# Value products with V as the weights, divided probabilities, three V buffers and new orders in six attention layers

### What is the reference?

```python
# x: (4, 512, 128); HEADS = 16, DIM_HEAD = 64, WINDOW = 32, INNER = 1024
def attn_layer(x, Wqkv, qs, ksc, Wo):
    q, k, v = jnp.split(x @ Wqkv, 3, -1)
    q, k, v = (sh(q), sh(k), sh(v))               # (b, heads, n, 64)
    q, k = l2norm(q) * qs, l2norm(k) * ksc
    q = q * cos * scale + rotate_half(q) * sin * scale
    k = k * cos * inv + rotate_half(k) * sin * inv
    return local_attention(q, k, v).transpose(0, 2, 1, 3).reshape(b, n, INNER) @ Wo

def local_attention(q, k, v):                     # windows of 32 rows
    # each window looks at itself and the window before it: 64 keys
    sim = jnp.einsum('bhwie,bhwje->bhwij', bq, bk2) * QK_SCALE
    attn = jax.nn.softmax(jnp.where(mask, -jnp.finfo(sim.dtype).max, sim), -1)
    return jnp.einsum('bhwij,bhwje->bhwie', attn, bv2)

for i in range(DEPTH):                            # DEPTH = 6
    x = attn_layer(shift_tokens(x), Wqkv[i], q_scale[i], k_scale[i], Wo[i]) + x
    x = ffn_layer(shift_tokens(x), ln_g[i], ln_b[i], W1[i], b1[i], W2[i], b2[i]) + x
```

### What was edited?

In a value product V becomes the weights (64 keys by 64 columns of a head) and the probabilities move (64 keys by 32 rows), so that attended values come out with the head's columns on partitions. The transposes of the attended values (`turn_o`) and VectorE's `take_attended` go; `divide` multiplies the probabilities in place by the inverse sums, and `turn_p` waits for it. `copy_o` copies the products straight to `oT`, whose pairs are now split by head parity; the output weights then lie as the product wants them and come in one DMA instead of four. V has three buffers instead of two. Banks are assigned anew (`ROOM`), the value products and their copies come one period later, and the steps of each engine stand in a new order.

```diff
@@ -79,15 +80,14 @@
         eps = sb("eps", [P, SEQT])
         qT = sb("qT", [P, PAIRS, P])
         kT = sb("kT", [P, PAIRS, W + SEQ])
-        v = sb("v", [P, 2, 2, PAIRS * DH])
+        v = sb("v", [P, 3, 2, PAIRS * DH])
         vwin = sb("vwin", [P, 2, WT, PAIRS * DH])
         probs = sb("probs", [P, 2, PAIRS, 2, W2])
         smax = sb("smax", [P, 2, PAIRS])
         rsum = sb("rsum", [P, PAIRS, 2])
         rinv = sb("rinv", [P, PAIRS, 2])
         pT = sb("pT", [P, PAIRS, P])
-        attended = sb("attended", [P, PAIRS, 2, DH])
-        oT = sb("oT", [P, PAIRS, P])
+        oT = sb("oT", [P, 2, PAIRS // 2, P])
         stats = sb("stats", [P, SEQT, 2, 6])
         meanvar = sb("meanvar", [P, SEQT, 2])
         rstd = sb("rstd", [P, SEQT])
@@ -104,18 +104,18 @@
         names = ("cleared loaded ready weights placed0 placed1 tail0 tail1 x_turned xT_copied "
                  "q_made q_squared q_rotated q_added q_summed q_roped q_turned qT_copied "
                  "k_made k_squared k_rotated k_added k_summed k_roped k_turned kT_copied clamped newtoned rnorm_made "
-                 "v_made v_copied scored maxed scores_taken exped p_turned p_copied p_summed rinv_made o_summed o_copied "
-                 "o_turned oT_copied y_made y_added stats_made b2_added var_made var_eps rstd_made ropes_made "
+                 "v_made v_copied scored maxed scores_taken exped p_turned p_copied p_summed rinv_made p_normed o_summed "
+                 "oT_copied y_made y_added stats_made b2_added var_made var_eps rstd_made ropes_made "
                  "offset_made xn_made xn_turned xnT_copied shifted h_made gelu_made h_ready f_made x_done").split()
         s = {n: ctx.enter_context(nc.semaphore("l_" + n)) for n in names}
         placed, tail = (s["placed0"], s["placed1"]), (s["tail0"], s["tail1"])
-        PLACED, TAIL, LOADS = 14 * 16, 2 * 16, 11 * 16
+        PLACED, TAIL, LOADS = 14 * 16, 2 * 16, 8 * 16
         CLEARED = 3
 
 
-        ROOM = {"XS": 4, "K": 0, "V": 1, "PT": 2, "Y": 3, "H0": 2, "H1": 1, "H2": 0, "O": 2, "QT": 1, "KT": 0, "Q": 1, "S": 2, "XN": 4, "OT": 0, "XT": 3, "F": 4}
+        ROOM = {"K": 0, "QT": 1, "XT": 4, "H0": 2, "H1": 1, "H2": 0, "O": 2, "XS": 3, "F": 3, "KT": 1, "V": 0, "S": 2, "Q": 1, "PT": 0, "XN": 3, "Y": 4}
         FREED = {"Q": ("q_squared",), "K": ("k_squared",), "V": ("v_copied",), "QT": ("qT_copied",),
-                 "KT": ("kT_copied",), "S": ("scores_taken",), "PT": ("p_copied",), "O": ("o_copied",), "OT": ("oT_copied",),
+                 "KT": ("kT_copied",), "S": ("scores_taken",), "PT": ("p_copied",), "O": ("oT_copied",),
                  "H": ("gelu_made", "h_ready"), "XT": ("xT_copied",), "XN": ("xnT_copied",), "XS": ("xn_made",), "Y": ("y_added",),
                  "F": ("x_done",)}
 
@@ -156,10 +156,7 @@
                 at_least(sp, s["x_done"], BATCH * (layer - 1))
                 loads = [(wqkv[:, p, :], w["wqkv"][layer]), (w1[:, p, :], w["w1"][layer]), (w2[:, p, :, :], w["w2"][layer]),
                          (b1[:, p, :], w["b1"][layer]), (ln[:, p, :], w["ln"][layer]), (b2[:, p, :], w["b2"][layer]),
-                         (qkscale[:, p, :, :], w["qk"][layer])]
-                for a in range(2):
-                    for r in range(2):
-                        loads.append((wo[r * DH:(r + 1) * DH, p, a::2, :], w["wo"][layer][a * DH:(a + 1) * DH, r::2, :]))
+                         (qkscale[:, p, :, :], w["qk"][layer]), (wo[:, p, :, :], w["wo"][layer])]
                 for dst, src in loads:
                     sp.dma_start(dst, src).then_inc(s["weights"], 16)
 
@@ -169,10 +166,10 @@
                     sp.wait_ge(s["v_copied"], t + 1)
                     at_least(sp, s["o_summed"], t - 1)
                     for r in range(2):
-                        sp.dma_start(vwin[W2 * r:W2 * r + W, p, 0, :], v[P - W:P, 1 - p, r, :]).then_inc(tail[p], 16)
+                        sp.dma_start(vwin[W2 * r:W2 * r + W, p, 0, :], v[P - W:P, (t + 2) % 3, r, :]).then_inc(tail[p], 16)
                     for win in range(WT):
                         for r in range(2):
-                            rows = v[W * win:W * win + W, p, r, :]
+                            rows = v[W * win:W * win + W, t % 3, r, :]
                             sp.dma_start(vwin[W2 * r + W:W2 * r + W2, p, win, :], rows).then_inc(placed[p], 16)
                             if win + 1 < WT:
                                 sp.dma_start(vwin[W2 * r:W2 * r + W, p, win + 1, :], rows).then_inc(placed[p], 16)
@@ -290,15 +287,15 @@
             make_ropes(0)
             for n in PERIODS:
                 step, g = n % SEQT, n // SEQT
-                if step == 1:
-                    deviations(g - 2)
-                if step == 2:
-                    add_b2(g - 2)
-                add(0, n - 2)
-                add(1, n - 2)
                 norms(n - 2)
                 scale(0, n - 2)
                 scale(1, n - 2)
+                if step == 1:
+                    add_b2(g - 2)
+                add(0, n - 1)
+                add(1, n - 1)
+                if step == 0:
+                    deviations(g - 2)
                 if n >= 0 and n % (SEQT * BATCH) == 13:
                     make_ropes(n // (SEQT * BATCH) + 1)
 
@@ -341,13 +338,13 @@
 
             def copy_v(t):
                 if live(t):
-                    p = t % 2
                     act.wait_ge(s["v_made"], t + 1)
-                    at_least(act, placed[p], PLACED * (t // 2))
-                    at_least(act, tail[1 - p], TAIL * ((t + 1) // 2))
-                    if t == 1:
+
+                    at_least(act, placed[(t + 1) % 2], PLACED * ((t - 1) // 2))
+                    at_least(act, tail[t % 2], TAIL * (t // 2))
+                    if t == 2:
                         act.wait_ge(s["cleared"], CLEARED)
-                    nc.scalar.copy(v[:, p, :, :].rearrange("p r (j e) -> p j r e", e=DH),
+                    nc.scalar.copy(v[:, t % 3, :, :].rearrange("p r (j e) -> p j r e", e=DH),
                                    ring[:, room("V"), :, :].rearrange("p b (j r e) -> p (b j) r e", r=2, e=DH)
                                    ).then_inc(s["v_copied"], 1)
 
@@ -366,10 +363,10 @@
 
             def copy_o(t):
                 if live(t):
-                    act.wait_ge(s["o_turned"], t + 1)
+                    act.wait_ge(s["o_summed"], t + 1)
                     at_least(act, s["y_made"], t)
-                    nc.scalar.copy(oT[:, :, :].rearrange("p a b -> p (a b)"),
-                                   ring[:, room("OT"), :, :].rearrange("p b c -> p (b c)")).then_inc(s["oT_copied"], 1)
+                    nc.scalar.copy(oT[:, :, :, :].rearrange("p r m c -> p (r m c)"),
+                                   ring[:, room("O"), :, :].rearrange("p b c -> p (b c)")).then_inc(s["oT_copied"], 1)
 
             def copy_xn(g):
                 if lives(g):
@@ -399,22 +396,23 @@
 
             for n in PERIODS:
                 step, g = n % SEQT, n // SEQT
-                copy_q(n - 2)
-                copy_k(n - 2)
                 if step == 0:
                     normalise(g - 2)
+                copy_p(n - 3)
+                if step == 0:
                     copy_xn(g - 2)
-                copy_o(n - 3)
                 square(0, n)
                 exps(n - 2)
-                copy_x(n + 1)
-                copy_v(n)
-                copy_p(n - 2)
+                copy_q(n - 1)
                 square(1, n)
                 if step == 0:
                     gelus(g - 2, 0)
                     gelus(g - 2, 1)
                     gelus(g - 2, 2)
+                copy_k(n - 1)
+                copy_o(n - 3)
+                copy_x(n + 2)
+                copy_v(n)
 
         @block.tensor
         def _(pe):
@@ -491,7 +489,7 @@
 
             def turn_p(t):
                 if live(t):
-                    pe.wait_ge(s["exped"], t + 1)
+                    pe.wait_ge(s["p_normed"], t + 1)
                     out = take("PT", t).rearrange("p b c -> p (b c)")
                     for j in range(PAIRS):
                         last = nc.tensor.transpose(out[:, j * P:(j + 1) * P],
@@ -507,31 +505,24 @@
                         pe.wait_ge(tail[p], TAIL * (t // 2 + 1))
                         take("O", t)
                     out = view("O")
-                    for j in range(half * PAIRS // 2, (half + 1) * PAIRS // 2):
+                    for m in range(half * PAIRS // 4, (half + 1) * PAIRS // 4):
                         for win in range(WT):
                             for r in range(2):
-                                rows = slice(r * DH, (r + 1) * DH)
-                                last = nc.tensor.matmul(out[W * win:W * win + W, r, j * DH:(j + 1) * DH],
-                                                        pT[rows, j, W * win:W * win + W],
-                                                        vwin[rows, p, win, j * DH:(j + 1) * DH], start=True, stop=True)
```

(77 more changed lines are left out.)

### What does the profiler show before the change?

The page is one execution under the profiler, slowest core; times in us unless marked ns, Lnnn a source line. Parts: engine busy times, 40 slices in busy tenths (PEclk is TensorE's granted clock), DMA queues, the critical chain, the costliest instruction groups (busy, mean ns, idle before and its releaser), DMA issues. The chain is left out here.

```text
span 2271.6 us, 85945 instructions
## 1 busy us (share of the span) xinstructions
PE 2067.2 (91%) x36531; PEld 1395.7 (61%) x36531; DVE 1474.9 (65%) x2264; ACT 1267.0 (56%) x1844; POOL 1424.2 (63%) x2297
## 2 busy tenths in 40 slices
PE   3788888865999999999999999999999999999995
PEld 2355555543666766666666676666766667666664
DVE  4144444444777877767777677777777777777762
ACT  2466676622555555555555555555655656555652
POOL 1144444437777867777677686677776777767670
PEclk9699999987999999999999999999999999999997
DMA  1899999923224322243222332224222242222220
GB/s 50 252 335 353 340 350 333 326 72 102 72 61 106 75 59 61 60 106 73 59 59 61 104 74 60 59 62 108 71 60 62 60 109 68 63 62 61 63 62 19
DMA packets 124954, 260.62 MB, mean 115 GB/s; under 512 B 29300, under 2 KB 40224, under 8 KB 123808
## 3 DMA queue, kind: packets, MB, share of 16 engines
q1 hardware_dynamic: 107168, 188.03, 30.1%
q10 hardware_dynamic: 17408, 67.11, 9.1%
HBM read 86.08 MB, written 68.29 MB: 68 GB/s over the span
## 5 line engine op out<-in xcount | busy, mean ns | idle before, releaser
L238 POOL TENSOR_TENSOR roped<-turned 128x512 f32<-128x512 f32 x384 | 475.8, 1274 | 334.2 <-PE ring L460 328.7
L450 PE MATMUL ring<-wqkv,xT 128*128 128x512 f32 x1152 | 544.0, 608 | 14.8 <-ACT oT L371 9.9
L617 DVE TENSOR_TENSOR turned<-ring,ropes 128x1024 f32<-128x1024 f32 x384 | 449.6, 1213 | 71.2 <-PE ring L450 71.0
L273 POOL TENSOR_TENSOR roped<-roped,rnorm 128x1024 f32<-128x1024 f32 x192 | 361.3, 1903 | 7.6
L1048 POOL TENSOR_SCALAR less<-less,lowest 128x512 f32<-128x512 f32 x256 | 174.4, 692 | 287.1 <-DVE lowest L1024 287.1
L450 PEld LDWEIGHTS ring<-wqkv,xT 128*128 128x128 f32 x1152 | 205.4, 190 | 217.7 <-issue 202.4
L1024 DVE CUSTOM_DVE_ANT_0 less<-ps_b,shifted 128x512 f32<-128x512 f32 x256 | 166.7, 689 | 254.6 <-PE ps_b L962 125.8
L371 ACT COPY oT<-ring 128x1024 f32<-128x1024 f32 x96 | 97.2, 1012 | 294.7 <-PE ring L525 292.8
L662 DVE TENSOR_TENSOR attended<-ring,rinv 128x1024 f32<-128x1024 f32 x96 | 117.6, 1225 | 208.1 <-PE ring L514 208.1
L626 DVE TENSOR_REDUCE ss<-squares 128x16 f32<-128x1024 f32 x192 | 228.7, 1191 | 2.7 <-ACT squares L312 2.6
L962 PE MATMUL ps_b<-posm,qvT 32*128 32x512 f32 x512 | 158.9, 693 | 68.3 <-DVE lowest L1024 49.5
(11 more groups left out here) (123 smaller groups left out, 3438.2 us busy)
## 6 DMA issues: line engine op xcount, KB each, us to landing
vwin<-v SPq DMA_DIRECT2D x1536, 64.0 KB, 2.0
scratch_w<-wrows SPq DMA_DIRECT2D x64, 1026.0 KB, 10.7
shifted<-scratch_w ACTq DMA_DIRECT2D x64, 1024.0 KB, 12.0
wqkv<-in_l_wqkv SPq DMA_DIRECT2D x6, 1536.0 KB
wo<-in_l_wo SPq DMA_DIRECT2D x24, 128.0 KB
w<-in_l_w SPq DMA_DIRECT2D x6, 342.0 KB
w<-in_l_w SPq DMA_DIRECT2D x6, 171.0 KB
out_dram<-x SPq DMA_DIRECT2D x1, 1024.0 KB, 5.1
```

Source lines behind the costliest of these rows:

```text
L238: nc.gpsimd.tensor_tensor(halves[2][:, :, side, :], halves[0][:, :, side, :], halves[1][:, :, 1 - side, :], ALU.add).then_inc(s[name + "_a ...
L273: nc.gpsimd.tensor_tensor(whole, whole, norm, ALU.mult).then_inc(s[name + "_roped"], 1)
L450: last = nc.tensor.matmul(out[:, half, :], xT[:, t % SEQT * P:(t % SEQT + 1) * P], wqkv[:, layer_of(t), at + half * 512:at + (half + 1) * ...
L617: ins = nc.vector.tensor_tensor(turned[:, n, part, :].rearrange("p (h d) -> p h d", d=DH), heads, table, ALU.mult)
```

### What were the times without the change?

| | before |
|---|---|
| median of 3 | 2282.76 us |
| profiled execution | 2273.64 us |
| its span | 2271.6 us |
| PE (TensorE matmul) busy | 2067.2 us (91%) |
| DVE (VectorE) busy | 1474.9 us (65%) |
| POOL (GpSimd) busy | 1424.2 us (63%) |
| ACT (ScalarE) busy | 1267.0 us (56%) |

### What was expected?

TensorE was taken to bound the layers, at 18 us a tile; 2283 us less 105 us for the transposes, with value products unchanged and waits about cancelling, gave 2178 us. Predicted: 2175 us, between 2100 and 2235.

### Did it help?

Run time went down by 3.1%.

The changed kernel takes 2209.95 us (four executions, 2206.75 to 2212.61) against 2282.64 us for the kernel before beside it: ratio 0.9686, 95% interval 0.9656 to 0.9715, faster by 72.7 us. The prediction was 2175 us with a range of 2100 to 2235.

What follows compares the result with a forecast made beforehand.

Steps and rivals of the forecast that it cites:

- The sign and the limit: In the layers TensorE, busy 390.85 of 400 us, sets the pace; chance of faster 0.87, no difference 0.04, slower 0.09.
- The transposes, counted as 105 us: TensorE loses the eight transposes of the attended values, a block of 1.09 us a tile: 105 us over 96 tiles.
- The value products, counted as unchanged: On TensorE, half the columns moved and twice the weight columns loaded were taken to leave 1.77 us a tile unchanged.
- The waits, counted as nothing on balance: New short waits of 0.1 us a tile, 10 us, about offset by the removed waits and the early final addition.
- The strongest one: Wide weight loads don't overlap and double the value products: 170 us more, 2348 us; slower in all had chance 0.09.
- The other, bubbles at the bank that scores and products share: Bubbles of over 1.1 us a tile at that bank would undo the gain; slower in all had chance 0.09.
- The division: VectorE's 1.23 us division moves ahead of the probabilities' transposes, same 1024 elements; some 4.8 us a tile is free there.

### Why was the prediction right, and where it missed?

In this part, "the stretch" is the time of 95 tiles, from the first start to the last start of the scores, read from the profiles. It leaves out the first stage, and the same work gave it within some 3 us.

**The sign and the limit were right.** The forecast was that TensorE, busy 98% of the time in the layers, sets the pace, so that taking eight transposes a tile off it makes the kernel faster. It did: 2282.64 to 2209.95 us, and TensorE stayed the limit (396.74 of 400 us busy). The main cause of the gain is the removed transposes. Two kernels in the new order that differ only in eight transposes a tile (one makes those of the probabilities twice) show it: the stretch took 1648.6 us with them and 1570.1 us without, 78.5 us less. The two ran in different groups of runs; by their times, each as a ratio to the kernel before beside it, the difference is 61 us. Taken out of the kernel before alone, in its old order, the transposes gave 51.6 us of the stretch (2271.87 to 2224.53 us in all).

**The gain was oversized, 105 us forecast and 72.7 us measured.** Three terms were mis-sized, and they did not all miss the same way: the new order gave a gain that the sum did not have and so hid part of the miss.

- *The transposes, counted as 105 us.* They were counted by the length of their block, 1.09 us a tile. From its start to the next block's it is 0.93 us, 89 us over 96 tiles, since each block's end overlaps the next one's start. In the new order they are worth 61 to 78.5 us, in the old order 51.6: TensorE then waited 15.6 us for the exponential where it had waited 4.9, and stalled 37.6 us inside the scores where it had stalled 18.3, while 9.9 us of waits for a shared bank went away. In the old order some two fifths of the transposes' time was not gained.

- *The value products, counted as unchanged.* This is the step that failed. With V as weights they took 219.1 us instead of 168.0, 16.6 ns a record instead of 12.3. With only their form put back the stretch fell from 1605.1 to 1570.1 us: the new form costs 35.0 us (28 us by the ratios of the times). The prediction expected the halved movement to offset the doubled load. Moving 64 columns instead of 32 cost only 6.0 us, so the halved movement was worth almost nothing. Two differences are left: the 64-column load, whose record takes 135 ns against 105, and the number of places of the array that take turns, which the new form halves from eight to four. Exchanging which rows of the array follow each other changed nothing (219.1 us both ways), but using two places in turn instead of four raised the products to 280.0 us with the load's record still at 134 ns. So the places have a share, and no run separates it from the share of the load's width. The Trainium skill's page "TensorE: Matmul & The Clock Gate", section "LDWEIGHTS (loading the stationary operand)", says that a load's time goes with its columns, whatever its rows. By direction the 105 and 135 ns agree; both loads have 64 rows, so the part on rows is not tested here. The same page, under "The mechanism", says that a load overlaps running products only when the row group differs; here the alternation of the row halves made no difference to the pace.

- *The waits, counted as nothing on balance.* With as many products and transposes on TensorE as before, the new order with its placement of the division and its buffers took 1648.6 us of stretch against 1665.4: it is worth 16.8 us by itself, and up to 38 us by the ratios of the times. It turns the probabilities at the end of a period and uses them in the next one; with it the scores' busy and idle time together fell from 201.5 to 175.9 us, most of it stalls inside the scores. It also gives some back: Q's projection stands between two blocks of small products, and a projection takes 1.92 us ahead of small products but 1.72 us ahead of full ones. With Q moved ahead of both halves of the scores the stretch fell by another 12.9 us. The Trainium skill's page "TensorEngine Tiling (Array Packing)", under "Key Properties", says that changing the tiling mode drains the engine; the trace agrees, with 0.2 us where small products follow a projection.

In the stretch, 16.8 and 78.5 us less and 35.0 us more make the measured 60.3 us less, as they must, since each is the step from one kernel to the next. 6.3 us more come at the ends.

**The ways to slower.** The strongest one had wide loads that don't overlap and so double the products, 1.77 us a tile more. It looked at the right term: they took 0.54 us a tile more. That it is the loads not overlapping is not shown. The other, bubbles at the bank that scores and products share, did not come: TensorE idled 2.4 us ahead of the value products and 0.8 us ahead of the scores in the whole execution.

**The division was placed rightly, but it is not the same length.** It takes 1439 ns in the mean rather than the 1225 ns of the old one, ahead of the transposes of the probabilities, and TensorE has 0.0 us of idle time ahead of those transposes: the order gives it room. The longer mean comes from 25 of the 96 divisions, which take 1.44 to 2.20 us and each started while GpSimd was adding; the others take 1.22 us. GpSimd waits in turn and is busy 88.4 us more, and TensorE waits 11.9 us for it where it waited 1.9. The prediction had no term for that.

What stays open: the stalls of up to 2.5 us inside the scores in the old order, for which the trace has no releaser. Two halves of the scores back to back in the new order did not bring them (3.3 us). A narrow load at only four places was not tried, so the shares of the load's width and of the number of places are not parted. The kernel with the old amount of work in the new order ran in a group in which the kernel before took 2305.19 us and was not profiled, so the new order's 17 to 38 us are not narrowed down.

### What carries over to other kernels?

On a full engine, count a block from its start to the start of the next, and ask what was made behind it: the same transposes were worth 52 us in the old order and 61 to 79 us in the new one, which gives the next input a period to be ready. When operands of small products are swapped, price the load and the number of places of the array, not the columns moved: with 64 products of 64 rows at a time, a 64-column load at four places cost 16.6 ns a record and a 32-column load at eight places 12.3 ns, and for the first it made little difference whether 32 or 64 columns moved. Group small products together: a projection ahead of small products cost some 0.2 us more than one ahead of full ones. When a VectorE operation moves from PSUM to SBUF, look at what GpSimd does at that time.

### What did the runs show of the hardware that was not expected?

- Doubling the moved columns of a small float32 product, 32 to 64, left its pace nearly as it was: 219.1 to 224.1 us for 12288 records. Two places in turn instead of four took 280.0 us.
- A projection of four records took 1.72 us ahead of full-array transposes and 1.92 us ahead of small products.
- VectorE's division with both inputs and the output in SBUF and GpSimd's additions of 128x512 elements held each other up: 39 of 384 additions took 2.24 to 2.33 us instead of some 1.28, each of them beside a division, and 25 of 96 divisions took 1.44 to 2.20 us instead of 1.22. The mean of the additions went from 1274 to 1376 ns. A division that read PSUM was not held up in any of 96 tiles.
- The first stage, which all kernels share, varied more than the layers: the first scores of the layers began at 546.9 to 573.3 us. The stretch of the layers repeated within 0.3 us in one pair of kernels with the same products in another order, and within 2.6 us in another.
